# Three steps of the query softmax made by POOL in place of DVE, with a new order list, in an eight-image vision tower

## The chip, the cores and the metric

One core of a Trainium2 chip. The time is device microseconds of one execution. A measurement gives the median of several executions; the profile is of one more execution, with its own time. Five engines take part: PE (TensorE, matmul), DVE (VectorE), ACT (ScalarE), POOL (GpSimd) and SP (SyncE, which issues most transfers).

## The reference

Eight images of 64 channels x 64 x 64 pass through three blocks, each of them added to its input after a layer norm over the last axis of 64: an involution (a 3 x 3 filter computed per pixel), an attention block with its MLP, and an FFN with routed experts. The change lies in the attention. With `xm` of shape 8 images x 8 heads x 2048 tokens x 32:

```python
q = softmax(xm @ Wq, axis=-1)      # over the 4 values of a head and token
k = softmax(xm @ Wk, axis=-2)      # over the 2048 tokens
v = xm @ Wv
kv = einsum('bhnr,bhnd->bhrd', k, v)
qkv = einsum('bhnr,bhrd->bhnd', q, kv)
fx = qkv.reshape(b, n, 256) @ Wo + bo + x
out = gelu(layernorm(fx) @ W1 + b1) @ W2 + b2 + fx
```

The query softmax takes the largest of 4 values from each of them, an exponential, a sum over the 4, and a division.

## The kernel before, in words

Each image goes through four stages: A (involution and statistics of the first norm), B (attention), M (MLP), C (experts and output). A slot is one pass over the list `SLOT_ORDER` (line 123). In a slot stage A works on image s, B on s-1, M on s-2 and C on s-3 (`LAG`, line 72; a stage written with `+` is one image further back, with `-` one further on). Slots 3 to 7 hold all four stages. The list is written out by hand, and every engine runs its own entries of it in the order of the list, in one instruction stream; there is no scheduler. So the list only sets the order on each engine. What holds an engine back is a semaphore wait at the head of its stream, and everything behind that instruction on the same engine waits too.

The names that matter here, with their lines:

- The logits of queries and keys lie in `lg` (128 partitions x 2 x 32 rows x 32), queries at index 0. On DVE, `kmax` (844) takes the keys' largest value of each column, `qmax` (849) the queries' largest of 4 into `qrow` (852) and the difference (854), `kshift` (857) subtracts the keys' maximum, `pool` (877) sums the keys' exponentials, `qsum` (867) sums the queries' (870), takes a reciprocal (872) and multiplies (874). ACT makes the two exponentials (`qmax` 576, `kshift` 580). PE then turns the queries (`qt`, 1131), forms the keys' product (`pool`, 1109; `mix`, 1119; `mixt`, 1126) and applies it (`attend`, 1141).
- `mix` (884) and `mixt` (889) on DVE bring the keys' product into `khT`, `gT4` and `gmix`.
- The statistics of each norm are made by DVE (`stats`, 828, sixteen rows a call in two halves) and finished by POOL (`statistics`, 469, ten small instructions on 16 columns, the last of them a power, 494). `norm0` (503), `norm2` (528) and `norm3` (532) are these for the three norms, each in two halves, 0 and 1.
- POOL also makes three long kinds of instruction, on 1024 columns: in `norm0` the difference (508), in `z` (517) the product (521), in `fx` (523) the sum (525). DVE's `scale` (838) is a product on the same array between them.
- After `norm3` ACT applies the third norm in 16 activations a half (`apply3`, 595), rounds it (`split3`, 603), and DVE takes the rest (`split3`, 928). After `norm2` DVE applies the second (`apply2`, 912), ACT rounds (`split2`, 587), DVE takes the rest (922).
- `low` (943) on DVE is the rest of the rounded gelu; `regroup` (809), `filters` (821) and `conv` (802) belong to stage A, `ft` (934) and `z3t` (938) copy turned tiles.

POOL's entries in a slot are, in order: `B+ norm2 1`, `A+ norm0 1`, `B z 0`, `B z 1`, `M norm3 0`, `A norm0 0`, `B norm2 0`, `B fx 0`, `M norm3 1`, `B fx 1`.

Of the kernel before, what the change touches and what calls it, by code (L numbers as in the profile page):

```python
# [82 lines left out]
class Banks:  # L83
# [40 lines left out]
  C z3t 1, M w1 0 1, A conv 0, M w1 0 2, M ft 1, B+ split2 1, B+ norm2 1, M low 0, A conv 1, M w1 0 3, C z3t 2,  # L124
  A conv 2, M low 1, M w1 1 0, M w1 1 1, C z3t 3, B logits 0, A conv 3, M w2 0 0, M w2 0 1, C z3t 0, M low 2,
  M w1 1 2, M w1 1 3, M w2 0 2, B zt 1, A regroup 0, M ft 2, C wi 0, A filters 0 0, C wi 1, A filters 1 0,
  A prepare 0, M ft 3, M w2 0 3, B scale 1, M w1 2 0, A+ norm0 1, B z 0, B logits 1, C e1 0, A filters 0 1,
  M w2 1 0, A filters 1 1, B zt 2, A filters 0 2, C wi 2, A filters 1 2, B zt 3, M w1 2 1, B z 1, A regroup 1,
  M w2 1 1, M low 3, M stats3 0, A filters 0 3, A filters 1 3, M low 4, B logits 2, M w2 1 2, M w1 2 2,
  A regroup 2, M w2 1 3, A regroup 3, B logits 3, A regroup 4, A patches 0, A patches 1, C e2 0, A patches 2,  # L130
  A patches 3, M w1 2 3, A involve 0, M norm3 0, B kmax, A regroup 5, C e1 1, C wi 3, B qmax, A involve 1,
  B kshift, M w1 3 0, M w1 3 1, A norm0 0, A prepare 1, C e2 1, M w2 2 0, M stats3 1, C e1 2, A stats0 0,
  A patches 4, B pool, M w2 2 1, M w1 3 2, M w1 3 3, M low 5, C e1 3, A patches 5, C e2 2, A stats0 1, B qsum,
  B mix, C wi 4, A regroup 6, M low 6, B mixt, A patches 6, C wi 5, M w2 2 2, B norm2 0, B qt 0, M low 7,
  M apply3 0, B experts, M w2 2 3, B attend 0, B stats2 0, M w2 3 0, M w2 3 1, B attend 1, C e1 4, A prepare 2,
  C e2 3, B qt 1, B stats2 1, M w2 3 2, M stats3 2, M w2 3 3, M stats3 3, M split3 0, C e2 4, A regroup 7, B fx 0,
  C e1 5, A load, A involve 2, C wi 6, A stats0 2, C wi 7, B attend 2, C e2 5, C e1 6, A prepare 3, B- scale 0,
  B stats2 2, B attend 3, C e1 7, B stats2 3, C e2 6, A patches 7, C e2 7, A involve 3, M norm3 1, B apply2 0,
# [1124 lines left out]
```

## Time and profile before

| | |
|---|---|
| median of 3 executions | 756.59 us (756.37 to 761.07) |
| the profiled execution, its own time | 755.41 us |
| its span, first to last instruction | 753.6 us |
| busy share of the span: PE, DVE, ACT, POOL | 86%, 81%, 71%, 59% |
| chain that ended last, by engine | DVE 44%, PE 22%, ACT 11%, POOL 10% |

The span is the stretch that the profile shows; 1.81 us of the execution's time lie outside it. The share of an engine is its busy time over the whole span, start and end included, where few stages run. The chain that ended last is followed back from the last instruction, at each step to what released it. The times of the other views count from the start of the span.

### The profile page before, as it was taken

To read this page: it belongs to the slowest core of one execution; us is meant where nothing else is said; L and a number is where in the kernel's file an instruction comes from. 1 tells how busy PE (TensorE), PEld (TensorE's weight loads), DVE (VectorE), ACT (ScalarE), POOL (GpSimd) and SP (SyncE) were. 2 spreads that over 40 slices of the span, in tenths; PEclk is the share of its full clock that TensorE was granted. 3 is DMA by queue.
4 is the path that set the end of the run, shared out by engine and by line. 5 is a ranking of instruction groups with operands and counts; after the bars stand their busy time and mean duration, and the time that the engine had idled before them with its cause. 6 is when DMAs were issued, how large, how long until landed. Compare 5 with 4: busy or idle time off the path is not lost.

```text
span 753.6 us, 16903 instructions
## 1 busy us (share of the span) xinstructions
PE 650.2 (86%) x6201; PEld 457.9 (61%) x6201; DVE 611.7 (81%) x1486; ACT 538.3 (71%) x921; POOL 444.4 (59%) x650
## 2 busy tenths in 40 slices
PE   2667874986599999999999999999999879988887
PEld 0545752675367676767677767676766646654534
DVE  7776857998899989998999989998999878784311
ACT  1223332785589988898889888989898878789752
POOL 0066239828982898289918991889278942923300
PEclk9878777999699999999999999999999999999999
DMA  6241028000500061006100520052000300120223
GB/s 87 69 66 53 3 61 109 1 2 1 80 2 9 23 107 37 8 16 107 45 8 16 88 65 8 16 85 67 9 17 16 78 8 15 29 65 22 51 63 71
DMA packets 60982, 31.68 MB, mean 42 GB/s; under 512 B 42660, under 2 KB 55780, under 8 KB 60900
## 3 DMA queue, kind: packets, MB, share of 16 engines
q1 hardware_dynamic: 59628, 30.59, 21.3%
q8 instruction: 50, 0.82, 0.5%
q14 instruction: 32, 0.26, 0.1%
q10 hardware_dynamic: 1272, 0.01, 0.1%
HBM read 20.09 MB, written 10.50 MB: 41 GB/s over the span
## 4 chain that ended last, share of the span: by engine, by line
DVE 44%; PE 22%; ACT 11%; POOL 10%; issue 8%; SPq 3%; DMA 0%; ACTq 0%; DVEq 0%; POOLq 0%
DVE bn L830 6%; DVE ge_lo L945 6%; ACT normed L600 4%; POOL st L494 4%; DVE wide L823 3%; DVE zn L841 3%; PE psum L1146 3%; PE psum L1202 2%; SPq L355 2%; PE psum L1197 2%; DVE z L918 2%; DVE kmx L846 2%; PE psum L1209 2%; DVE kmx L879 2%; DVE y L806 2%
## 5 line engine op out<-in xcount | busy, mean ns | idle before, releaser
L484 POOL TENSOR_TENSOR st<-bn 128x16 f32<-128x16 f32 x48 | 28.1, 585 | 208.7 <-DVE bn L830 208.2
L494 POOL TENSOR_TENSOR st<-st,neg_half 128x16 f32<-128x16 f32 x48 | 141.9, 2956 | 3.8
L613 ACT ACTIVATE gelu<-psum,b_col 128x512 f32<-128x512 f32 x128 | 83.9, 683 | 17.7 <-PE psum L1170 11.5
L600 ACT ACTIVATE normed<-h,st 128x64 f32<-128x64 f32 x256 | 86.4, 427 | 0.8 <-POOL st L534 0.8
L945 DVE TENSOR_TENSOR ge_lo<-gelu,ge_hi 128x1024 f16<-128x1024 f32 x64 | 78.6, 1228 | 9.0 <-ACT ge_hi L618 8.4
L830 DVE BATCH_NORM_STATS2 bn<-h 128x6 f32<-128x64 f32 x512 | 70.1, 210 | 3.5 <-ACT h L562 3.1
L618 ACT ACTIVATE ge_hi<-gelu 128x1024 f16<-128x1024 f32 x64 | 67.6, 1057 | 5.9
L1202 PE MATMUL psum<-hid_b,ew 128*128 128x512 f32 x128 | 66.8, 606 | 2.8 <-ACT hid_b L626 2.7
L1197 PE MATMUL psum<-hid_a,ew 128*128 128x512 f32 x128 | 66.4, 602 | 0.3 <-ACT hid_a L622 0.3
L556 ACT ACTIVATE xpatch<-psum 108x512 f32<-108x512 f32 x64 | 36.3, 593 | 42.1 <-PE psum L1062 41.7
L1209 PEld LDWEIGHTS psum<-fo_w,hid_c 128*128 128x128 f32 x512 | 61.8, 192 | 0.8
L1209 PE MATMUL psum<-fo_w,hid_c 128*128 128x64 f32 x512 | 60.6, 271 | 0.0
L965 DVE TENSOR_TENSOR h<-psum,h 128x512 f32<-128x512 f32 x32 | 21.9, 687 | 47.2 <-PE psum L1209 47.0
L1183 PE MATMUL psum<-w_hi,ge_hi 128*128 128x64 f16 x512 | 56.3, 194 | 0.6 <-DVE ge_lo L945 0.6
L1183 PE MATMUL psum<-w_hi,ge_lo 128*128 128x64 f16 x512 | 56.3, 194 | 0.0
L1153 PE MATMUL psum<-ident,sp 128*128 128x128 f16 x512 | 40.7, 225 | 18.1 <-DVE sp L925 16.2
L1183 PE MATMUL psum<-w_lo,ge_hi 128*128 128x64 f16 x512 | 56.3, 194 | 0.0
L1169 PE MATMUL psum<-fT,w_hh 128*128 128x512 f16 x128 | 50.6, 395 | 4.6 <-ACT gelu L613 2.5
L1183 PEld LDWEIGHTS psum<-w_hi,ge_hi 128*128 128x128 f16 x512 | 47.9, 100 | 10.8 <-issue 5.1
L626 ACT ACTIVATE hid_b<-psum,ew 128x512 f32<-128x512 f32 x64 | 43.6, 681 | 12.7 <-PE psum L1197 12.7
L631 ACT ACTIVATE hid_c<-psum,ew 128x512 f32<-128x512 f32 x64 | 43.7, 682 | 12.6 <-PE psum L1202 11.9
L1183 PEld LDWEIGHTS psum<-w_lo,ge_hi 128*128 128x128 f16 x512 | 46.3, 99 | 8.5 <-issue 0.9
(208 smaller groups left out, 1833.8 us busy)
## 6 DMA issues: line engine op xcount, KB each, us to landing
ew<-expert_w SPq DMA_DIRECT2D x64, 129.0 KB, 2.0
out<-h SPq DMA_DIRECT2D x64, 128.0 KB, 2.4
xpad<-in_x SPq DMA_DIRECT2D x8, 288.0 KB, 5.5
xpad<-in_x SPq DMA_DIRECT2D x8, 272.0 KB, 4.3
xpad<-in_x SPq DMA_DIRECT2D x8, 256.0 KB, 6.6
expert_w<-sp SPq DMA_DIRECT2D x2, 1024.0 KB, 10.1
xpad<-in_x SPq DMA_DIRECT2D x8, 240.0 KB, 6.5
z3T<-in_constants SPq DMA_DIRECT2D x1, 134.0 KB
```

Of the source, the lines that this page charges most:

```text
L494: link(pool.tensor_tensor(s[:, 7, :], s[:, 6, :], neg_half[:, 0:HT], ALU.pow))
L600: ins = act.activation(u[:, t - HT * g, :], v[:, t, :], ACT.Identity, scale=s[:, 7, t:t + 1], bias=s[:, 1, t:t + 1])
L613: act.activation(gelu[:, u % 2, f, :], psum[:, b, :], ACT.Gelu, bias=b1_col[:, f:f + 1]).then_inc(freed[b], 1)
L618: act.activation(ge_hi[:, u % 3, :, :], gelu[:, u % 2, :, :], ACT.Copy).then_inc(ge_high, 1)
L631: act.activation(hid_c[:, :, :, SEGC * s:SEGC * s + SEGC], segment(psum[:, b, :]), ACT.Relu, bias=ew[:, s % WE_RING, LAYERS * HID + 1:LAYE ...
L830: ins = dve.bn_stats(bn[kind][:, t, :], ap[:, W * t:W * t + W])
L945: dve.tensor_tensor(ge_lo[:, u % 3, :, :], gelu[:, u % 2, :, :], ge_hi[:, u % 3, :, :], ALU.subtract).then_inc(ge_low, 1)
L1169: pe.matmul(psum[:, b, :], w1_hh[:, f], x, start=True, stop=False)
L1183: mm = pe.matmul(psum[:, b, W * t:W * t + W], g[:, u % 3, f, n:n + P], w[:, f, :], start=False, stop=(f == 1 and g is ge_lo), skip_group_c ...
L1197: pe.matmul(psum[:, b, :], ew[:, s % WE_RING, 0:HID], hid_a[:, s % 2, :], start=True, stop=True).then_inc(filled[b], 1)
L1202: pe.matmul(psum[:, b, :], ew[:, s % WE_RING, HID:2 * HID], hid_b[:, s % 2, :], start=True, stop=True).then_inc(filled[b], 1)
L1209: mm = pe.matmul(psum[:, b, W * k:W * k + W], hid_c[:, TPC * c + k, :, :].rearrange("p hh c -> p (hh c)"), fo_w[:, :], start=False, stop=T ...
```

## The change

POOL makes the difference, the sum and the product of the query softmax. DVE keeps the largest of 4 and the reciprocal. In place of one reduction over 4, POOL makes two additions: of pairs into `qT` (a tile that is free then), 512 columns, and of the two halves of a pair into `qrow`, 256 columns. One semaphore that counted five steps becomes six semaphores. The whole list is new; in it POOL gets `qmax`, `qsum` and `qnorm`.

```diff
+  M w1 2 2, M stats3 1, A patches 2, A regroup 4, A involve 0, M w1 2 3, B kmax, M norm3 0, M low 4, M w1 3 0,
+  A patches 3, B kshift, C e1 1, A patches 4, B qmax, M low 5, C e1 2, A regroup 5, M w1 3 1, M w2 2 0,
...
 # POOL
+            ql = lg[:, 0, :, :].rearrange("p t (h r) -> p t h r", r=KR)
+            pairs = qT[:, :, :].rearrange("p c n -> p (c n)").rearrange("p (t h r) -> p t h r", h=HEADS, r=2)
+            by_row = qrow[:, :, :].unsqueeze(3).to_broadcast([P, HR, HEADS, KR])
+            def qmax(im):
+                pool.wait_ge(q_max, im.i + 1)
+                pool.tensor_tensor(ql, ql, by_row, ALU.subtract).then_inc(q_diff, 1)
+            def qsum(im):
+                pool.wait_ge(q_exp, im.i + 1)
+                bank_b.full(pool, before(im), "attend", CHUNKS - 1)
+                pool.tensor_tensor(pairs, ql[:, :, :, 0:2], ql[:, :, :, 2:4], ALU.add).then_inc(q_half, 1)
+                pool.wait_ge(q_half, im.i + 1)
+                pool.tensor_tensor(qrow[:, :, :], pairs[:, :, :, 0], pairs[:, :, :, 1], ALU.add).then_inc(q_sum, 1)
+            def qnorm(im):
+                pool.wait_ge(q_inv, im.i + 1)
+                pool.tensor_tensor(ql, ql, by_row, ALU.mult).then_inc(q_norm, 1)
...
 # ACT, qmax
-                act.wait_ge(q_step, Q_STEPS * im.i + 2)
+                act.wait_ge(q_diff, im.i + 1)
...
 # DVE, qmax and qsum
-                dve.tensor_reduce(qrow[:, :, :], ql, AX.X, ALU.max).then_inc(q_step, 1)
-                dve.wait_ge(q_step, Q_STEPS * im.i + 1)
-                dve.tensor_tensor(ql, ql, qrow[:, :, :].unsqueeze(3).to_broadcast([P, HR, HEADS, KR]),
-                                  ALU.subtract).then_inc(q_step, 1)
+                dve.tensor_reduce(qrow[:, :, :], ql, AX.X, ALU.max).then_inc(q_max, 1)
...
-                dve.wait_ge(q_exp, im.i + 1)
-                dve.tensor_reduce(qrow[:, :, :], ql, AX.X, ALU.add).then_inc(q_step, 1)
-                dve.wait_ge(q_step, Q_STEPS * im.i + 3)
-                dve.reciprocal(qrow[:, :, :], qrow[:, :, :]).then_inc(q_step, 1)
-                dve.wait_ge(q_step, Q_STEPS * im.i + 4)
-                dve.tensor_tensor(ql, ql, qrow[:, :, :].unsqueeze(3).to_broadcast([P, HR, HEADS, KR]),
-                                  ALU.mult).then_inc(q_step, 1)
+                dve.wait_ge(q_sum, im.i + 1)
+                dve.reciprocal(qrow[:, :, :], qrow[:, :, :]).then_inc(q_inv, 1)
...
 # PE, qt
-                    pe.wait_ge(q_step, Q_STEPS * im.i + Q_STEPS)
+                    pe.wait_ge(q_norm, im.i + 1)
```

POOL's entries in a slot are now: `B+ norm2 0`, `B+ fx 0`, `M+ norm3 1`, `B+ fx 1`, `B+ norm2 1`, `A+ norm0 1`, `B z 0`, `M norm3 0`, `B qmax`, `B qsum`, `B z 1`, `B qnorm`, `A norm0 0`. Read as a ring these are the old ones in the old cyclic order, but for `z 1`, which went behind `norm3 0`, and the three new ones.

The two softmaxes on DVE, in a slot with all four stages, before (`kmx` first is `kmax`, the second is `pool`; `qrow` is `qmax` and `qsum`; `kmc`, `kmb` and the difference from `psum` are `kshift`; `ge_lo` is `low`; `bn` is `stats3 1` with `stats0 0`, then `stats0 1`):

```order
L846 TENSOR_REDUCE kmx<-lg 128x32
L819 COPY xrun<-xpad 128x432
L852 TENSOR_REDUCE qrow<-lg 128x256
L854 TENSOR_TENSOR lg<-lg,qrow 128x1024
L859 TENSOR_REDUCE kmc<-psum 32x1
L861 COPY kmb<-kmc 32x128
L864 TENSOR_TENSOR lg<-lg,psum 128x1024
L830 BN_STATS bn<-h_1 128x6 x16
L879 TENSOR_REDUCE kmx<-lg 128x32
L882 COPY ksum<-kmx 128x128
L945 TENSOR_TENSOR ge_lo<-gelu,ge_hi 128x1024
L830 BN_STATS bn<-h_1 128x6 x8
```

`qsum`'s three instructions stand right behind these, then `mix`. The same place now, from `kshift`'s last instruction on (`bn` here is `stats0 0` with `stats0 1`; `kinv` and `khT` are `mix`):

```order
L881 TENSOR_TENSOR lg<-lg,psum 128x1024
L872 TENSOR_REDUCE qrow<-lg 128x256
L956 TENSOR_TENSOR ge_lo<-gelu,ge_hi 128x1024
L839 COPY xrun<-xpad 128x432 x2
L890 TENSOR_REDUCE kmx<-lg 128x32
L893 COPY ksum<-kmx 128x128
L886 RECIPROCAL qrow<-qrow 128x256
L897 RECIPROCAL kinv<-psum 128x1
L898 COPY khT<-psum 64x32
L850 BN_STATS bn<-h_1 128x6 x16
```

`kshift` went ahead of `qmax`, with one `low` between `kmax` and it; `stats3 1` went ahead of `kmax`; the reciprocal and `mix` went ahead of `stats0`, and with the reciprocal its wait for POOL's sum.

POOL before, from the end of `norm0 1` over both `z` to the head of `norm3 0`:

```order
L513 TENSOR_TENSOR st<-st 128x16
L514 TENSOR_TENSOR st<-st 128x16
L521 TENSOR_TENSOR z<-zn,st 128x1024 x2
L484 TENSOR_TENSOR st<-bn 128x16
L485 TENSOR_TENSOR st<-bn 128x16
```

POOL now, from the end of `norm3 0` over the three new steps to the head of `norm0 0` (`lg` is `qmax` and `qnorm`, `qT` and `qrow` are `qsum`, `z` is `z 1`):

```order
L495 TENSOR_TENSOR st<-st,neg_half 128x16
L554 TENSOR_TENSOR st<-st 128x16
L530 TENSOR_TENSOR lg<-lg,qrow 128x1024
L535 TENSOR_TENSOR qT<-lg 128x512
L537 TENSOR_TENSOR qrow<-qT 128x256
L522 TENSOR_TENSOR z<-zn,st 128x1024
L541 TENSOR_TENSOR lg<-lg,qrow 128x1024
L485 TENSOR_TENSOR st<-bn 128x16
```

`norm0 0` stood right behind `norm3 0`; now five instructions stand between, three of which wait for DVE or ACT.

## Rows read from the trace of the kernel before

**Rows 1.** Busy time by stretch: start:end, length, then PE, PEld, DVE, ACT, POOL.

```profile
312.14:389.21 77.07, 74.99 (x770) 54.23 (x766) 71.39 (x174) 66.29 (x114) 55.59 (x80) 1.00 0.23 43
...
543.33:617.90 74.57, 67.94 (x686) 48.58 (x682) 63.63 (x156) 62.42 (x107) 57.05 (x80) 0.98 0.12 30
```

**Rows 2.** Groups by line, DVE, whole span: busy, mean ns, idle before.

```profile
L854 DVE TENSOR_TENSOR lg<-lg,qrow 128x1024 f32<-128x1024 f32 x8 | 9.8, 1225 | 0.3
L874 DVE TENSOR_TENSOR lg<-lg,qrow 128x1024 f32<-128x1024 f32 x8 | 9.8, 1224 | 0.3
...
L870 DVE TENSOR_REDUCE qrow<-lg 128x256 f32<-128x1024 f32 x8 | 9.6, 1203 | 0.0
```

**Rows 3.** Waits in one full slot (312.14 to 389.21): total, times, longest.

```profile
DVE sp L931 <- ACT sp L606: 1.6, 1, 1.6
...
PE psum L1122 <- DVE khT L887: 0.7, 1, 0.7
```

**Rows 4.** DVE in order of time from 312 us: start, duration, instruction, idle before.

```profile
312.05 1.22 DVE L852 TENSOR_REDUCE qrow<-lg 128x256 f32<-128x1024 f32 x1
313.31 1.22 DVE L854 TENSOR_TENSOR lg<-lg,qrow 128x1024 f32<-128x1024 f32 x1
...
318.70 1.92 DVE L879 TENSOR_REDUCE kmx<-lg 128x32 f32<-128x1024 f32 x1
...
320.81 1.22 DVE L945 TENSOR_TENSOR ge_lo<-gelu,ge_hi 128x1024 f16<-128x1024 f32 x1
...
324.19 1.75 DVE L872 RECIPROCAL qrow<-qrow 128x256 f32<-128x256 f32 x1
...
327.12 0.16 DVE L886 RECIPROCAL kinv<-psum 128x1 f32<-128x1 f32 x1
...
327.29 0.37 DVE L819 COPY xrun<-xpad 128x432 f32<-128x432 f32 x1
...
343.46 2.25 DVE L841 TENSOR_TENSOR zn<-zn,st 128x1024 f32<-128x1024 f32 x1
...
358.38 1.22 DVE L931 TENSOR_TENSOR sp<-normed,sp 128x1024 f16<-128x1024 f32 x1 [1.62 <-ACT sp L606]
...
377.11 1.21 DVE L841 TENSOR_TENSOR zn<-zn,st 128x1024 f32<-128x1024 f32 x1
...
399.01 1.10 DVE L830 BATCH_NORM_STATS2 bn<-h 128x6 f32<-128x64 f32 x8
```

**Rows 5.** POOL in order of time, the same slot.

```profile
323.20 0.24 POOL L484 TENSOR_TENSOR st<-bn 128x16 f32<-128x16 f32 x1
...
328.44 2.12 POOL L508 TENSOR_TENSOR zn<-h,st 128x1024 f32<-128x1024 f32 x1
330.63 1.28 POOL L509 TENSOR_TENSOR st<-st 128x16 f32<-128x16 f32 x1
...
337.04 0.23 POOL L484 TENSOR_TENSOR st<-bn 128x16 f32<-128x16 f32 x1 [1.07 <-DVE bn L830]
...
342.27 2.36 POOL L525 TENSOR_TENSOR h<-h,z 128x1024 f32<-128x1024 f32 x1
344.58 1.23 POOL L484 TENSOR_TENSOR st<-bn 128x16 f32<-128x16 f32 x1
...
350.80 0.22 POOL L534 TENSOR_TENSOR st<-st 128x16 f32<-128x16 f32 x1
...
374.24 1.90 POOL L521 TENSOR_TENSOR z<-zn,st 128x1024 f32<-128x1024 f32 x1
```

**Rows 6.** ACT in order of time, the same slot.

```profile
316.19 1.06 ACT L576 ACTIVATE lg<-lg 128x1024 f32<-128x1024 f32 x1
...
351.86 5.41 ACT L600 ACTIVATE normed<-h,st 128x64 f32<-128x64 f32 x16
```

**Rows 7.** Chain that ended last, slot 1: start, length, what.

```profile
80.53 1.22 DVE lg L854
82.69 1.23 DVE lg L864
```

More of the change, by code:

```diff
@@ L60 @@
 LN_STEPS = {0: 11, 2: 6, 3: 6}
-Q_STEPS, K_STEPS = 5, 5
+K_STEPS = 5
 ROW_NORMS = (3,)
@@ L123 @@
 SLOT_ORDER = """
[L124 to L138, printed above, removed]
@@ L139 @@
-  C out 0, A stats0 3, B split2 0, M apply3 1, C out 1, C out 2, M- ft 0, M split3 1, C out 3, B apply2 1, B fx 1,
-  B- zt 0, M- w1 0 0
+  M w1 0 0, B+ apply2 1, A conv 0, M w1 0 1, M ft 1, M low 0, B+ split2 1, A conv 1, B+ norm2 0, B logits 0,
+  M w1 0 2, A conv 2, M w1 0 3, C z3t 2, B+ fx 0, M low 1, C z3t 3, M w2 0 0, A regroup 0, M w1 1 0, A conv 3,
+  M+ norm3 1, M w1 1 1, B zt 1, M w2 0 1, C z3t 0, B+ fx 1, M ft 2, M low 2, M w1 1 2, M w2 0 2, A filters 0 0,
+  B+ norm2 1, M w2 0 3, C wi 0, C wi 1, M w1 1 3, M ft 3, A filters 1 0, B scale 1, A prepare 0, B logits 1,
@@ new lines @@
+  A+ norm0 1, A filters 0 1, C e1 0, M w1 2 0, M low 3, M w2 1 0, B zt 2, B z 0, A filters 1 1, C wi 2,
+  A regroup 1, A filters 0 2, M w2 1 1, B zt 3, M w1 2 1, A filters 1 2, M w2 1 2, A filters 0 3, M stats3 0,
+  B logits 2, A filters 1 3, M w2 1 3, A patches 0, A regroup 2, B logits 3, A patches 1, C e2 0, A regroup 3,
+  M w1 2 2, M stats3 1, A patches 2, A regroup 4, A involve 0, M w1 2 3, B kmax, M norm3 0, M low 4, M w1 3 0,
+  A patches 3, B kshift, C e1 1, A patches 4, B qmax, M low 5, C e1 2, A regroup 5, M w1 3 1, M w2 2 0,
@@ new lines @@
+  A regroup 6, M w2 2 1, A involve 1, B pool, A prepare 1, C e2 1, M w1 3 2, C wi 3, B qsum, B mix, M w1 3 3,
+  A stats0 0, C e2 2, A stats0 1, M w2 2 2, B mixt, A patches 5, A prepare 2, M low 6, A patches 6, C e1 3, B qt 0,
+  M low 7, C wi 4, C wi 5, M w2 2 3, A regroup 7, B experts, B attend 0, M apply3 0, M w2 3 0, B stats2 0, A load,
+  C e1 4, M w2 3 1, B attend 1, B stats2 1, M stats3 2, A involve 2, M w2 3 2, M w2 3 3, B qt 1, C e2 3,
+  B attend 2, M split3 0, C e1 5, B z 1, C e2 4, C e2 5, C wi 6, B- scale 0, B stats2 2, A patches 7, C wi 7,
@@ L141 @@
+  M stats3 3, A stats0 2, B qnorm, C e1 6, B attend 3, C e1 7, B stats2 3, B apply2 0, C e2 6, A stats0 3, C e2 7,
+  A involve 3, A prepare 3, B split2 0, A norm0 0, M apply3 1, C out 0, C out 1, M- ft 0, C out 2, M split3 1,
+  C out 3, B- zt 0, C- z3t 1
 """
@@ L293, in tower_kernel @@
         z_ready, scale_ready, zn_ready = sem("z_ready"), sem("scale_ready"), sem("zn_ready")
-        q_step, k_step, q_exp, k_exp = sem("q_step"), sem("k_step"), sem("q_exp"), sem("k_exp")
+        k_step, q_exp, k_exp = sem("k_step"), sem("q_exp"), sem("k_exp")
+        q_max, q_diff, q_half, q_sum, q_inv, q_norm = [sem(n) for n in ("q_max", "q_diff", "q_half", "q_sum", "q_inv", "q_norm")]
         fx_added, n2_ready, hi2, lo2 = sem("fx_added"), sem("n2_ready"), sem("hi2"), sem("lo2")
@@ L535, in norm3 @@
                 assert link_count[3] == (g + 1) * LN_STEPS[3]
-            slots(pool, {"norm0": norm0, "z": first_norm, "norm2": norm2, "fx": fx, "norm3": norm3})
+            slots(pool, {"qmax": qmax, "qsum": qsum, "qnorm": qnorm, "norm0": norm0, "z": first_norm, "norm2": norm2, "fx": fx, "norm3": norm3})
         @block.scalar
@@ L867, in qsum @@
             def qsum(im):
-                ql = lg[:, 0, :, :].rearrange("p t (h r) -> p t h r", r=KR)
-                dve.wait_ge(q_exp, im.i + 1)
-                dve.tensor_reduce(qrow[:, :, :], ql, AX.X, ALU.add).then_inc(q_step, 1)
-                dve.wait_ge(q_step, Q_STEPS * im.i + 3)
-                dve.reciprocal(qrow[:, :, :], qrow[:, :, :]).then_inc(q_step, 1)
-                dve.wait_ge(q_step, Q_STEPS * im.i + 4)
-                dve.tensor_tensor(ql, ql, qrow[:, :, :].unsqueeze(3).to_broadcast([P, HR, HEADS, KR]),
-                                  ALU.mult).then_inc(q_step, 1)
+                dve.wait_ge(q_sum, im.i + 1)
+                dve.reciprocal(qrow[:, :, :], qrow[:, :, :]).then_inc(q_inv, 1)
             def pool(im):
```

## The prediction

> **What bounds the kernel now.** I read the busy times by stretch first. In a slot with all four stages PE is busy 74.99 of 77.07 us, DVE 71.39, ACT 66.29, POOL 55.59 [rows 1]. The reader is to see that no engine has much room, and that POOL, which gets the work, has the most. PE's figure is a floor too: with every idle moment of PE gone a slot would still take 75.0 us.
>
> Next I read the waits of such a slot [rows 3]. They are short. DVE's longest is 1.6 us, for ACT at `split3`, so `split3` is where DVE meets another engine. That is the place to follow from one image to the next in the rows by time, and it gives a ring:
>
> - DVE runs from `split3 1`, at 358.38 us, to the end of `stats0 1`, at 400.1 us: 41.7 us with hardly a gap [rows 4].
> - POOL then runs `norm0 0`, `norm2 0`, `fx 0`, `norm3 1`. One slot earlier this was 323.20 to 351.02 us, 27.8 us, of which 1.07 us was a wait for DVE [rows 5].
> - ACT starts `apply3 1` 0.8 us later, at 351.86 us, and it takes 5.41 us [rows 6]. ACT's rounding follows, and DVE's `split3 1` starts 6.5 us after `apply3 1` did [rows 4].
>
> With 0.2 us between `stats0 1` and `norm0 0` this adds up to 77.0, the slot. The ring holds only 1.9 us of waiting (1.07 and 0.8), which is all that a quicker DVE outside it could win here.
>
> The rows of DVE and POOL must be read beside each other for one more thing. POOL's `fx` ran from 342.27 to 344.63 us; DVE's `scale`, started at 343.46, took 2.25 us where the other `scale` took 1.21. When it was at work, a POOL instruction of 16 columns took 1.23 us where its twin took 0.24 [rows 4, 5]. So a DVE instruction with both sources in SBUF and a POOL instruction don't run together: the later one waits for the earlier one's end.
>
> **What the change takes away.** Per image DVE loses a difference (1.225 us), a sum (1.203) and a product (1.224), 3.65 us [rows 2]. Times 8 that is 29 us of busy time. It is no gain by itself: what counts is the ring above, and in it only the difference goes (1.2 us), since sum and product stood behind `stats0 1`. The new order puts the reciprocal (1.75 us), `mix` (0.2, from 0.16 for its first instruction) and one more `regroup` (0.37) ahead of `stats0 1` [rows 4]. DVE's part of the ring is then 41.7 - 1.2 + 1.75 + 0.2 + 0.3 = 42.75 us, before any new wait.
>
> **What it adds.** POOL's product `z` took 1.90 us for 1024 columns with one source spread over many, and `fx` with two whole sources 2.36 [rows 5]. The difference and the product with `qrow` spread over 4 lie between these; I take 1.9, since `z` is the like kind. The two additions have no row. From below each costs as a small instruction, 0.24 us; from above as a whole `fx`, 2.36; by a line between the two, 512 columns take 1.3 us and 256 take 0.75 [rows 5]. I take the line. POOL is busy 5.9 us longer per image, 61.5 of 77: still no bound by itself.
>
> The Trainium skill, page GPSIMD Engine Reference, section 4.1 Engine selection, says that for two-source elementwise work POOL is about half as fast as DVE. This trace shows less of a gap, 1.90 us against 1.21 for the same shape. By the page's factor the difference would take 2.4 us instead of 1.9, and the wait below would be 0.5 us longer for it.
>
> **The new wait.** DVE now waits for POOL's sum before the reciprocal, and `mix`, `stats0` and all of DVE's stream stand behind it. I count from the end of DVE's largest of 4. DVE goes on with `low` (1.22 us), two `regroup` (0.7), the keys' sum (1.92) and its copy (0.2), 4.0 us [rows 4]. POOL's difference comes behind `low`, which has both sources in SBUF and starts first: it runs from 1.2 to 3.1 us. ACT's exponential (1.06 us) ends at 4.15 [rows 6], the two additions at 6.2. So DVE waits 2.2 us. The wait is 1.0 us if POOL should not have to wait for `low`, 2.7 with 2.36 us for the difference, and 4.9 if both additions cost as a whole `fx`.
>
> The product on POOL needs no time of its own. The reciprocal ends at 8.0 us, POOL is at `z 1` till then, the product ends at 10, and `norm0 0`, behind it, waits for `stats0 1` until 10.2 anyway. If that cover were gone, `norm0 0` would start later by as much, on the ring.
>
> PE's `mix` waited 0.7 us for DVE's `khT` before [rows 3]. `khT` comes at 8.2 us now, when PE has just done the keys' product; I leave it at 0.7.
>
> **POOL's part of the ring.** Without the 1.07 us wait it is 26.75 us. Of these 0.2 are a `norm0` difference that took 2.12 instead of 1.90, and two times 1.0 are small instructions held by a DVE instruction (1.28 and 1.23) [rows 5]. Free of such holds it is 24.5 us, and L is what they cost in the new order: between 0 and 2.25 (as before) or more. I estimate where they fall from the new order and the durations above. `scale 0` lands inside the long power of `norm2 0`, which holds nothing. `apply2 0` reaches the small instructions of `norm3 1`: one hold of 1.0 us. I take L = 1.0.
>
> **The sum.** DVE 42.75, wait 2.2, POOL 24.5, ACT 6.5 and hand-overs of 0.2 make 76.2 us; with L 77.2 against 77.07. There are six distances between the softmaxes of images 1 and 7, the last of them 74.57 us long [rows 1] with the same POOL part: 6 x 0.13 = +0.8 us. In slot 1 the ring isn't closed yet and the keys' chain sets the pace. There `qmax`'s two instructions stood ahead of `kshift` (1.22 each, the second at 80.53, the key difference at 82.69) [rows 4, 7]. 2.4 us less about 0.3 for PE's turn, uncovered then, is -2.1 us. At the end of the kernel the keys' chain is shorter and the queries' longer by about 1 us each; I take 0. That is 755.41 + 0.8 - 2.1 = 754.1 for an execution like the profiled one. The median lies 1.2 us above that execution: 755.
>
> **The rivals.** *Faster: the sum is in time.* POOL gets hold of its difference before `low`, and the holds fall into the powers (L = 0). For it speaks that in the old order a full slot has few holds. Against it, `low` has nothing to wait for and stands first. The ring would be 76.2 - 1.2 = 75.0, also PE's floor: 6 x -2.07 - 2.1 = -14.5, 742 us at the utmost. Halfway in the slot, 75.6 us, is -8.8 - 2.1, 746 us, and that I take as its time.
>
> *Slower: holds on the ring.* POOL's `norm2 0` and `norm3 1` meet `scale 0` and `apply2 0` with their small instructions, not with their powers. Each meeting costs 1.0 us, and `apply2` is two instructions, so L = 3.2. The slot is 79.4: 6 x 2.33 - 2.1 = +11.9, 768 us. It decides from L = 2.5 on (6 x 1.6 - 2.1 = +7.5). For it speaks that two of four chances were hit before; against it, that a shift of 1 us takes them apart. The Trainium skill, page Perfetto Trace Analysis, section Optimizing Scalar/DVE Operations, warns that moving operations between these two might not help, since they share a read port. The 2.25 us `scale` agrees; the rule gives no time of its own.
>
> **How the numbers follow.** A measurement of this kernel can tell about 1% from no change, so 749 to 764 counts as the same. The forecast, that DVE's freed time turns into waits on the ring, has 0.42. The faster rival has 0.34: it needs only L and the wait to be a microsecond smaller together. The slower has 0.24. The forecast's own range is 749 to 763. With the larger part of both rivals the range is 743 to 767; PE's floor stands at its lower end.
>
> **What would show it.** Right: DVE busy about 67.7 us in a full slot, POOL 61 to 62, DVE waiting about 2 us at the reciprocal and 3 to 6 us at `split3`, the slot within 1 us of 77. Wrong: DVE's waits at `split3` gone with PE near 75 (the faster rival), or POOL's 16-column instructions of `norm2 0` and `norm3 1` at 1.2 us (the slower one). A PE clock under 1.00 in full slots would be a cause that I haven't counted.

## The result, and the profile after

The changed kernel takes 753.34 us (median of 18 executions, 751.17 to 756.17). The kernel before, on the same chips, takes 758.16 us (18 executions, 755.34 to 763.70). The ratio is 0.9933, 95% interval 0.9915 to 0.9951: a small gain, short of 1%. The profiled execution has a span of 751.9 us, against 753.6 before. The page says of it:

```profile
PE 650.6 (87%) x6201; PEld 455.0 (61%) x6201; DVE 604.2 (80%) x1462; ACT 536.9 (71%) x921; POOL 493.9 (66%) x682
...
DVE 32%; POOL 20%; PE 20%; ACT 16%; issue 9%; DMA 1%; SPq 1%; POOLq 0%; ACTq 0%; DVEq 0%
```

POOL's share of the chain that ended last doubled, from 10 to 20%, and DVE's fell from 44 to 32. DVE lost three instructions per image, 29 us in all by [rows 2], but only 7.5 us of its busy time (611.7 before). Why, the rows of one slot tell.

The same stretches as [rows 1], cut at the start of DVE's largest of 4 (length, then PE, PEld, DVE, ACT, POOL):

```profile
314.44:392.04 77.60, 75.37 (x768) 53.80 (x767) 69.84 (x171) 66.03 (x115) 62.72 (x85) 1.00 0.23 43
392.04:468.35 76.31, 75.08 (x768) 53.84 (x767) 71.12 (x170) 66.02 (x115) 61.51 (x85) 1.00 0.24 43
544.67:617.98 73.31, 67.17 (x682) 47.20 (x681) 64.99 (x153) 62.33 (x107) 60.54 (x86) 1.00 0.13 31
```

A full slot fell from 77.07 to 76.31 us, but for one of 77.60. PE is now busy for all but 1.23 us of a slot, so little is left to win here.

DVE from the largest of 4 to the end of the statistics, in order of time [rows 4 before]:

```profile
392.04 1.22 DVE L872 TENSOR_REDUCE qrow<-lg 128x256 f32<-128x1024 f32 x1
393.17 1.23 DVE L956 TENSOR_TENSOR ge_lo<-gelu,ge_hi 128x1024 f16<-128x1024 f32 x1
394.32 2.48 DVE L839 COPY xrun<-xpad 128x432 f32<-128x432 f32 x2
396.73 1.95 DVE L890 TENSOR_REDUCE kmx<-lg 128x32 f32<-128x1024 f32 x1
398.71 0.54 DVE L893 COPY ksum<-kmx 128x128 f32<-128x128 f32 x1
399.20 1.75 DVE L886 RECIPROCAL qrow<-qrow 128x256 f32<-128x256 f32 x1
...
400.99 2.11 DVE L850 BATCH_NORM_STATS2 bn<-h 128x6 f32<-128x64 f32 x16
```

And POOL beside it [rows 5 before]:

```profile
393.33 2.94 POOL L530 TENSOR_TENSOR lg<-lg,qrow 128x1024 f32<-128x1024 f32 x1
397.44 1.04 POOL L535 TENSOR_TENSOR qT<-lg 128x512 f32<-128x512 f32 x1 [1.17 <-ACT lg L596]
398.55 0.62 POOL L537 TENSOR_TENSOR qrow<-qT 128x256 f32<-128x256 f32 x1
399.13 1.90 POOL L522 TENSOR_TENSOR z<-zn,st 128x1024 f32<-128x1024 f32 x1
401.04 2.01 POOL L541 TENSOR_TENSOR lg<-lg,qrow 128x1024 f32<-128x1024 f32 x1
403.24 0.23 POOL L485 TENSOR_TENSOR st<-bn 128x16 f32<-128x16 f32 x1 [0.19 <-DVE bn L850]
```

The reader is to see two things. POOL's difference (line 530) came 0.16 us behind `low` (956) and took 2.94 us in place of 2.0 (2.01 in e2 below, where nothing held it): it was held. While it ran, DVE's two `regroup` copies (839) took 2.48 us, where one took 0.37 before [rows 4]. They were held in turn, and their time counts as busy. So DVE shows no wait ahead of the reciprocal: its own stream reaches it at 399.20, and POOL's sum was done at 399.17.

What sets such a slot? In the view of the chain that ended last (start, length, what), the slot before from 389.12 us:

```profile
400.11 1.13 DVE qrow L870
401.27 1.76 DVE qrow L872
403.06 1.23 DVE lg L874
...
404.50 1.09 PE psum L1122 x16
```

And the slot now from 392.04 us:

```profile
393.33 2.95 POOL lg L530
396.30 1.06 ACT lg L596
...
415.66 1.13 PE psum L1157 x4
...
427.42 1.11 DVE bn L850 x8
```

Before, the chain went through DVE's sum, reciprocal and product to PE's `mix`, and no POOL instruction stood in it. Now it goes through POOL's `norm3 0` and difference to ACT's exponential, along ACT's stream to PE's `attend`, and back to DVE. POOL's part of the ring of the prediction, `norm0 0` to `norm3 1`, is in neither. The end of `norm3 1` (554), with ACT beside it, tells that it had time to spare:

```profile
427.49 0.22 POOL L554 TENSOR_TENSOR st<-st 128x16 f32<-128x16 f32 x1
```

```profile
427.28 1.05 ACT L612 ACTIVATE sp<-z 128x1024 f16<-128x1024 f32 x1
428.23 5.41 ACT L620 ACTIVATE normed<-h,st 128x64 f32<-128x64 f32 x16
```

POOL was done at 427.71, but ACT was at its rounding of the second norm (612) and began `apply3 1` (620) 0.52 us later. The chain is inferred and follows one path at each step, so a path that is shorter by some tenths of a microsecond doesn't show in it.

In the slot of 77.60 us the chain does go through the ring, and one thing more stands there. POOL's power of `norm3 1` (495) and DVE's `apply2 0` (929), first in that slot, then in the next:

```profile
347.03 4.04 POOL L495 TENSOR_TENSOR st<-st,neg_half 128x16 f32<-128x16 f32 x1
351.15 0.99 POOL L554 TENSOR_TENSOR st<-st 128x16 f32<-128x16 f32 x1
...
424.50 2.91 POOL L495 TENSOR_TENSOR st<-st,neg_half 128x16 f32<-128x16 f32 x1
```

```profile
347.10 1.21 DVE L929 TENSOR_TENSOR z<-z,st 128x1024 f32<-128x1024 f32 x1
...
358.71 1.23 DVE L942 TENSOR_TENSOR sp<-normed,sp 128x1024 f16<-128x1024 f32 x1 [2.44 <-ACT sp L626]
...
424.70 1.21 DVE L929 TENSOR_TENSOR z<-z,st 128x1024 f32<-128x1024 f32 x1
...
434.76 1.23 DVE L942 TENSOR_TENSOR sp<-normed,sp 128x1024 f16<-128x1024 f32 x1
```

With `apply2 0` 0.07 us behind the power's start, the power took 1.13 us longer and line 554 another 0.77; with 0.20 us between them nothing was held, though power and `apply2` ran side by side. The boundary is sharp, but not to be had from these starts. In the second profile of this kernel (e10 below) the two stood 0.07 us apart again, the power took its 2.91 us, and the slot 76.42:

```profile
346.73 2.91 POOL L495 TENSOR_TENSOR st<-st,neg_half 128x16 f32<-128x16 f32 x1
```

```profile
346.80 1.22 DVE L929 TENSOR_TENSOR z<-z,st 128x1024 f32<-128x1024 f32 x1
```

Over all profiles of this text, `apply2` began 0.06 or 0.07 us behind a power five times, and four times the power took 4.04 or 4.05 us. Where `apply2` came 0.10 to 0.40 us behind it, the power was never held.

Where the span's 1.70 us came from, cut at the starts of `kmax`, which keeps its place better than `qmax`:

| | before | after |
|---|---|---|
| start of the second `kmax` | 156.01 | 156.50 (+0.49) |
| second to eighth, six distances | 459.94 | 456.37 (-3.57) |
| eighth `kmax` to the end | 137.65 | 139.03 (+1.38) |

### The profile page after: what moved, and what is told of

Same layout as the page of the kernel before. It is cut to its first block, busy times and chain, and to the rows that moved or that the text cites. A ratio compares the mean times of both kernels' runs of the same rounds, so it can differ in the third digit from the quotient of the medians.

```text
span 751.9 us, 16895 instructions
## 1 busy us (share of the span) xinstructions
PE 650.6 (87%) x6201; PEld 455.0 (61%) x6201; DVE 604.2 (80%) x1462; ACT 536.9 (71%) x921; POOL 493.9 (66%) x682
## 4 chain that ended last, share of the span: by engine, by line
DVE 32%; POOL 20%; PE 20%; ACT 16%; issue 9%; DMA 1%; SPq 1%; POOLq 0%; ACTq 0%; DVEq 0%
POOL st L495 7%; ACT normed L620 5%; DVE bn L850 4%; PE psum L1220 4%; DVE wide L843 4%; DVE ge_lo L956 3%; PE psum L1213 3%; PE psum L1208 3%; DVE xrun L839 2%; DVE y L826 2%; DVE sp L936 2%; POOL st L513 2%; DVE zn L861 2%; POOL lg L530 2%; ACT gelu L633 2%
## 5 line engine op out<-in xcount | busy, mean ns | idle before, releaser
L495 POOL TENSOR_TENSOR st<-st,neg_half 128x16 f32<-128x16 f32 x48 | 143.6, 2992 | 3.8
L485 POOL TENSOR_TENSOR st<-bn 128x16 f32<-128x16 f32 x48 | 19.7, 411 | 147.9 <-DVE bn L850 147.3
L633 ACT ACTIVATE gelu<-psum,b_col 128x512 f32<-128x512 f32 x128 | 86.6, 683 | 7.5 <-PE psum L1181 7.3
L1208 PE MATMUL psum<-hid_a,ew 128*128 128x512 f32 x128 | 68.0, 616 | 2.6 <-ACT hid_b L646 1.8
L1164 PE MATMUL psum<-ident,sp 128*128 128x128 f16 x512 | 38.0, 224 | 25.9 <-DVE sp L936 23.1
L1164 PEld LDWEIGHTS psum<-ident,sp 128*128 128x128 f16 x512 | 32.2, 100 | 33.9 <-DVE sp L936 24.0
```

The lines of the kernel that those rows point to most:

```text
L495: link(pool.tensor_tensor(s[:, 7, :], s[:, 6, :], neg_half[:, 0:HT], ALU.pow))
L633: act.activation(gelu[:, u % 2, f, :], psum[:, b, :], ACT.Gelu, bias=b1_col[:, f:f + 1]).then_inc(freed[b], 1)
L1164: mm = pe.transpose(o[:, P * k:P * k + P], src[:, TPC * c + k, :], ident16[:, :])
L1208: pe.matmul(psum[:, b, :], ew[:, s % WE_RING, 0:HID], hid_a[:, s % 2, :], start=True, stop=True).then_inc(filled[b], 1)
```

## The experiments

My theory at this point: the slot is the ring of the prediction (DVE, POOL, ACT), and what a change does to it is its length plus the holds that it moves onto POOL's part. The rival: the new list, or DVE's busy time, does it. In the table a distance is from one start of the largest of 4 to the next. The first four runs shared a chip with the kernel before at 760.98 us, the next four at 760.15, the last three at 759.19.

| run | median | ratio to before, 95% interval | full slots |
|---|---|---|---|
| changed kernel | 753.34 | 0.9933 (0.9915 to 0.9951) | 76.3, one 77.6 |
| e1_list_only | 792.27 | 1.0429 (1.0383 to 1.0476) | 80.4 to 84.7 |
| e2_old_list | 800.19 | 1.0531 (1.0495 to 1.0567) | 83.4 |
| e3_diff_dve | 751.95 | 0.9891 (0.9858 to 0.9923) | 75.93 |
| e4_early_apply | 767.81 | 1.0112 (1.0083 to 1.0141) | 77.6 to 77.7 |
| e5_z_waits | 749.75 | 0.9880 (0.9840 to 0.9919) | 75.93 |
| e6_sum_dve | 783.50 | 1.0328 (1.0282 to 1.0375) | 78.9 to 83.7 |
| e7_product_dve | 789.12 | 1.0393 (1.0346 to 1.0441) | 82.4 to 82.9 |
| e8_before_again | 763.76 (one) | - | 77.05 |
| e9_product_late | 759.70 | 1.0019 (0.9998 to 1.0040) | 76.9 |
| e10_after_again | 754.03 | 0.9943 (0.9917 to 0.9968) | 76.3 |
| e11_z_waits_again | 750.33 | 0.9893 (0.9862 to 0.9923) | 75.92 |

**The list alone (e1_list_only).** The new list; all three steps on DVE where `qmax` and `qsum` stand.

```diff
-            slots(pool, {"qmax": qmax, "qsum": qsum, "qnorm": qnorm, "norm0": norm0, "z": first_norm, "norm2": norm2, "fx": fx, "norm3": norm3})
+            slots(pool, {"norm0": norm0, "z": first_norm, "norm2": norm2, "fx": fx, "norm3": norm3})
...
+                dve.tensor_tensor(ql, ql, qrow[:, :, :].unsqueeze(3).to_broadcast([P, HR, HEADS, KR]),
+                                  ALU.subtract).then_inc(q_diff, 1)
...
+                dve.tensor_reduce(qrow[:, :, :], ql, AX.X, ALU.add).then_inc(q_sum, 1)
...
+                dve.tensor_tensor(ql, ql, qrow[:, :, :].unsqueeze(3).to_broadcast([P, HR, HEADS, KR]),
+                                  ALU.mult).then_inc(q_norm, 1)
```

> The new list, but DVE makes the whole query softmax again (difference, sum and product; POOL has none of the three steps). Ring theory (a slot is as long as the way from DVE's split3 1 over stats0 1, POOL's norm0 0 to norm3 1 and ACT's apply3 1 back): in the changed kernel the reciprocal starts 6.0 us after the end of the largest of 4; here difference 1.2, low 1.2, two regroup 0.65, keys' sum and copy 2.1 and the sum 1.15 make 6.3, and the product adds 1.2 behind the reciprocal, so stats0 1 ends about 1.5 us later and a full slot takes 77.4 to 77.8 us instead of 76.3; whole 758 to 763 us. Order theory (the list made the gain, POOL's work is indifferent): slot 76.3, whole 753. Busy theory (a slot follows DVE's busy time): 3.65 us more per image, slot about 80, whole above 775.

Slots of 80.4 to 84.7 us, 792 us. That the list makes the gain is wrong. So was the ring theory's price: three steps of 3.65 us cost up to 8 us a slot. In the slot from 404.85 us the end of `stats0 1` came 3.3 us later after the largest of 4 than in the changed kernel, and behind it stood six held instructions of `norm0 0`, `norm2 0` and `norm3 1`, some 6 us; `apply3 1` waited 5.0 us for POOL. I had counted the length and not the holds. This run doesn't tell against the busy theory, which had given slots of about 80 and over 775 us; e3 and e9 do.

**The offload alone (e2_old_list).** The old list with the three POOL steps put into it; `norm3 0`, the product and `norm0 0` behind the sum.

```diff
...
+  A patches 3, M w1 2 3, A involve 0, B kmax, A regroup 5, C e1 1, C wi 3, B qmax, A involve 1,
+  B kshift, M w1 3 0, M w1 3 1, A prepare 1, C e2 1, M w2 2 0, M stats3 1, C e1 2, A stats0 0,
+  A patches 4, B pool, M w2 2 1, M w1 3 2, M w1 3 3, M low 5, C e1 3, A patches 5, C e2 2, A stats0 1, B qsum, M norm3 0, B qnorm, A norm0 0,
...
```

> POOL makes the three steps as in the changed kernel, but in the list of the kernel before, with POOL's norm3 0, qnorm and norm0 0 put behind qsum and nothing else moved. Ring theory: POOL's norm0 0 now stands behind the sums, norm3 0 and the product, and starts about 3 us later than before after stats0 1; a full slot takes 78 to 79.5 us, whole 763 to 772. Order theory: as the kernel before, 77.1 and 757. Busy theory: DVE 3.65 us freer per image, slot 74 to 75 and whole 735 to 742.

Slots of 83.4 us, 800 us: the direction was right, the size not. `norm0 0` began 5.2 us behind the end of `stats0 1` (429.09 against 423.90), where I had given about 3. POOL stood idle 10.1 us before the difference, then the power of `norm3 0` took 3.92 us and two small instructions of `norm3 1` 1.27 and 1.29; DVE waited 7.8 us at `split3`. Neither half pays by itself in the places tried. They cost 4.3 and 5.3%, and together they gain 0.7%.

**The difference back on DVE (e3_diff_dve).** All else as changed.

```diff
-            def qmax(im):
-                pool.wait_ge(q_max, im.i + 1)
-                pool.tensor_tensor(ql, ql, by_row, ALU.subtract).then_inc(q_diff, 1)
...
 # DVE, qmax
+                dve.wait_ge(q_max, im.i + 1)
+                dve.tensor_tensor(ql, ql, qrow[:, :, :].unsqueeze(3).to_broadcast([P, HR, HEADS, KR]),
+                                  ALU.subtract).then_inc(q_diff, 1)
```

> The changed kernel with the difference alone back on DVE, right behind the largest of 4; POOL keeps the sum and the product, the list is unchanged. Ring theory with holds: in the changed kernel POOL's difference takes 2.94 us, since low holds it for 1.1, and it holds the two regroup on DVE for 1.8 us in turn. Here the difference is done 1.2 us after the largest instead of 3.1, the exponential starts when ACT gets to it, 0.75 us earlier, and POOL's sum is there about 0.8 us earlier, although DVE is busy 1.2 us more per image. Full slot 75.4 to 75.9 us, whole 748 to 751: faster than the changed kernel. Busy theory: 1.2 us slower per slot, whole 760. Order theory: 753.

At the upper end of what the ring theory had: every slot 75.92 to 75.94 us. The reciprocal stands 6.3 us behind the largest of 4 in place of 7.2, and the two copies take 0.67 us again. The slot gains only 0.4 of these 0.9 us. What it lost is the path through POOL's difference, for which ACT's exponential had waited 0.8 us: in a full slot of e3 the chain has no POOL instruction at all. The slot, then ten microseconds of the end:

```profile
389.33:465.26 75.93, 74.87 (x768) 53.81 (x767) 69.44 (x172) 65.98 (x115) 59.06 (x84) 1.00 0.23 44
...
620.00:630.00 10.00, 8.57 (x31) 4.29 (x30) 3.50 (x5) 4.79 (x7) 3.37 (x2) 0.53 0.05 13
```

So the difference, the one step whose move shortens DVE's work in the ring, is the one that POOL should not have in this list. Yet the span was 752.9 us: the end behind the last largest of 4 took 138.76 us, against 133.92. The second line tells why: a granted clock of 0.53. What stood ahead of it, on POOL, DVE and PE:

```profile
619.47 1.90 POOL L522 TENSOR_TENSOR z<-zn,st 128x1024 f32<-128x1024 f32 x1
```

```profile
619.62 1.83 DVE L892 COPY ksum<-kmx 128x128 f32<-128x128 f32 x1
```

```profile
621.50 0.58 PE L1126 MATMUL psum<-ones_col,ksum 128*128 128x1 f32 x2 [1.43 <-DVE ksum L892]
...
623.79 0.63 PE L1179 MATMUL psum<-fT,w_hh 128*128 128x512 f16 x1
```

POOL's `z 1` began 0.15 us ahead of DVE's copy of the keys' sum, which took 1.83 us (median of the eight: 0.28). PE paused for it, and came back at the lower of its two levels, 1.2 GHz: the matmul of 0.38 us took 0.63 until 630 us. The six times of this kernel lie at 749.2 to 750.4 and at 753.5 to 754.7.

**`apply2 0` earlier (e4_early_apply).** To put DVE's two-input instructions among the small ones of `norm3 1`.

```diff
-  M stats3 3, A stats0 2, B qnorm, C e1 6, B attend 3, C e1 7, B stats2 3, B apply2 0, C e2 6, A stats0 3, C e2 7,
+  M stats3 3, A stats0 2, B apply2 0, B qnorm, C e1 6, B attend 3, C e1 7, B stats2 3, C e2 6, A stats0 3, C e2 7,
```

> The changed kernel with DVE's apply2 0 moved ahead of attend 3 and stats2 3, so that it runs about 2 us earlier, against the small instructions of POOL's norm3 1 and not inside its power; work unchanged. Hold theory: two small POOL instructions are held 1.0 us each, ACT's apply3 1 starts 1.5 us later in every full slot, slots 77.0 to 77.8 us (as the one slot of 77.60 in the changed kernel's profile, where the power itself was held), whole 757 to 761. Rival (holds don't matter, DVE's order does): ACT's rounding of the second norm comes 2 us earlier, slot 76.3 or less, whole 750 to 753.

```profile
430.03 1.08 POOL L488 TENSOR_TENSOR st<-st,neg_half 128x16 f32<-128x16 f32 x1
431.07 1.30 POOL L490 TENSOR_TENSOR st<-st,factor 128x16 f32<-128x16 f32 x1
```

Two held, 1.9 us over the 0.22 each of their like; `apply3 1` waited 1.44 us, `split3 1` 2.44, as in the odd slot above, and the slots are 77.6. The ring's part came as expected. The whole, 767.8, is above what I gave, because the first distance is 83.3 us in place of 77.9 and the end 3.6 us longer, which I had not thought of.

**The difference on DVE, `z 1` behind the copy (e5_z_waits).**

```diff
                 pool.wait_ge(zn_ready, 2 * im.i + (g + 1))
+                if g == 1:
+                    pool.wait_ge(k_step, K_STEPS * im.i + 4)
```

> The changed kernel with the difference back on DVE, and POOL's second z (L522) made to wait for DVE's copy of the keys' sum, which in the profile of the kernel without that wait comes 0.14 us ahead of z in most slots (395.42 against 395.56) and 0.15 us behind it in the last (619.62 against 619.47). There the copy took 1.83 us in place of 0.27, PE paused 1.43 us, and for the next 10 us the granted clock was 0.5. Theory: that race sets whether the kernel's times fall at 749.2 to 750.4 or at 753.5 to 754.7 (both groups were there). With the wait the copy takes 0.23 to 0.28 in every slot, the clock stays at 1.0 from the fifth slot to 700 us, the six distances stay at 75.9, and all runs lie at 748 to 751. Rival: the fall of the clock has another cause, and the two groups remain, 4 us apart. Second rival: z, later by some 0.15 us, makes norm0 0 later by as much in each slot, and the whole comes to 750 to 752.

The copy takes at most 0.50 us now, and the end 134.62 us in place of 138.76. The best kernel of the study, with e11 below: 12 executions from 747.0 to 753.0, none at 753.5 or more, where three of six were. It did not go as far as I said: the copy was to take 0.28 at most, four of the 12 lie above 751, and the profile still has 0.83 of the clock from 610 to 620 us. The hold was one cause of a fall at the end, not the only one.

**The sum alone, the product alone back on DVE (e6_sum_dve, e7_product_dve).**

```diff
 # e6: DVE, qsum, ahead of the reciprocal (POOL has no qsum)
+                dve.wait_ge(q_exp, im.i + 1)
+                dve.tensor_reduce(qrow[:, :, :], ql, AX.X, ALU.add).then_inc(q_sum, 1)
 # e7: DVE, qsum, behind the reciprocal (POOL has no qnorm)
+                dve.wait_ge(q_inv, im.i + 1)
+                dve.tensor_tensor(ql, ql, qrow[:, :, :].unsqueeze(3).to_broadcast([P, HR, HEADS, KR]),
+                                  ALU.mult).then_inc(q_norm, 1)
```

> The changed kernel with the sum alone back on DVE (one reduction in place of POOL's two additions). Length theory: the reduction took 1.20 us on DVE before, the copy of the keys' sum gets back the 0.3 that POOL's addition held it, so the reciprocal starts 0.9 later; of that 0.4 is the slack of a slot of 76.3, so slots of 76.8 to 77.2 and 756 to 760 us. Rival, from the run with no step on POOL, whose slots were 80 to 84.7 though the three steps are 3.7 us of DVE work: a later statistics step on DVE lets norm0's small instructions on POOL meet DVE's instructions with two inputs, each of which holds one by 1.0 to 1.3 us, so slots of 78.5 or more and over 768 us.

> The changed kernel with the product alone back on DVE, right behind the reciprocal. Length theory: DVE's statistics behind it start 1.2 us later, POOL loses 2.0 us that lay beside DVE's reciprocal and statistics, 0.4 of it is slack: slots of 77.0 to 77.4, 757 to 761 us. Rival: as for the sum, holds on POOL's small instructions, slots of 78.5 or more and over 768 us. A third outcome, slots of 76.3 as before, would show the product hidden on DVE as well.

Both rivals were right about the size, by far: by the medians, one instruction of 1.2 us costs 30 and 36 us. In e7 their cause is right too, in e6 in some slots only. In e7 the slot from 403.74 us can be added up. POOL's part of the ring, with each held instruction:

```profile
418.50 3.84 POOL L495 TENSOR_TENSOR st<-st,neg_half 128x16 f32<-128x16 f32 x1
...
430.27 1.08 POOL L493 TENSOR_TENSOR st<-st 128x16 f32<-128x16 f32 x1
431.43 1.08 POOL L494 TENSOR_TENSOR st<-st,factor 128x16 f32<-128x16 f32 x1
...
438.07 1.27 POOL L486 TENSOR_TENSOR st<-bn 128x16 f32<-128x16 f32 x1
439.31 1.29 POOL L487 TENSOR_TENSOR st<-bn 128x16 f32<-128x16 f32 x1
...
441.63 1.31 POOL L493 TENSOR_TENSOR st<-st 128x16 f32<-128x16 f32 x1
```

Over 2.91 for the power and 0.22 to 0.24 for the others that is 5.8 us. With the product's 1.2 it makes 7.0; the slot is 6.6 longer, 82.88 against 76.31, so 0.4 was to spare. In e6 the slot of 83.7 us from 324.82 has six such instructions, and that of 78.9 from 408.48 has none in the ring. There the two copies took 4.19 us: with no sum between them `z 1` follows the difference at once, and the copies were held by both:

```profile
412.67 2.04 POOL L522 TENSOR_TENSOR z<-zn,st 128x1024 f32<-128x1024 f32 x1
```

```profile
410.76 4.19 DVE L832 COPY xrun<-xpad 128x432 f32<-128x432 f32 x2
```

So the keys' sum reached PE 1.3 us later. PE stood idle for 1.3 us and went on at a lower granted clock:

```profile
417.00:423.00 6.00, 5.94 (x28) 3.03 (x29) 5.21 (x22) 3.58 (x6) 2.72 (x5) 0.72 0.07 22
```

The same run of matmuls behind that pause took 5.3 us, against 3.7 in the changed kernel. The chain of this slot goes from the copies over the keys' sum to PE; DVE's own sum stands behind that and isn't in it. The 2.6 us by which such a slot is longer are thus the pause and the clock (1.3 and 1.6, of which 0.3 were to spare). Neither theory had that path.

**The product on DVE, three steps later (e9_product_late).** Behind `stats0 1` and `mixt`.

```diff
-  A stats0 0, C e2 2, A stats0 1, M w2 2 2, B mixt, A patches 5, A prepare 2, M low 6, A patches 6, C e1 3, B qt 0,
+  A stats0 0, C e2 2, A stats0 1, M w2 2 2, B mixt, B qnorm, A patches 5, A prepare 2, M low 6, A patches 6, C e1 3, B qt 0,
```

> The product alone on DVE as in the run before, but three steps later on DVE: behind the statistics step 1 and the mixing of the heads (gmix), no longer between the reciprocal and the statistics. DVE does the same work as in that run, 789 us and slots of 82.9. Holds theory: of those 6.6 us over a slot of the changed kernel 1.2 were the product itself and some 5.9 were POOL instructions that DVE's two-input instructions held, since POOL's norm0 0 began later against them; with the statistics at their old place norm0 0 meets none of them, TensorE waits up to 0.9 us for the product (it wants it at 406.0 in the changed kernel's fifth slot, and gets it at 406.9), and slots are 76.3 to 77.5, the whole 752 to 761. Rival: DVE's busy time is what counts, and the product costs the same wherever it stands: slots over 80, over 775 us.

```profile
394.50:471.40 76.90, 75.13 (x768) 53.83 (x767) 71.81 (x171) 66.12 (x115) 60.09 (x84) 1.00 0.23 43
```

The same work on the same engine, 29 us less than in e7. So it is not DVE's busy time. It is the place of `stats0 1` against POOL's `norm0 0`. The product's own 1.2 us are off the ring here too, so it is the rows of e7, and not this run, that tell the length (1.2) from the holds (5.8). The price that stays, 0.6 us a slot, goes with PE's wait for the product, 1.6 us in that slot where I gave 0.9; the chain of the slot goes through the product.

**The kernel before, a second profile (e8_before_again).**

> The kernel before, unchanged, for a second profile. Its times lie in two groups, near 757.3 (mean granted clock 0.949) and near 761 (0.945). Theory: the upper group has one more stretch of about 10 us in which TensorE stands at the lower of its two levels, after a pause of PE, at a place where the profile shown has the higher level; the six distances between the query maxima stay at 77.0 to 77.1. Rival: the difference is spread over the slots, and each is some 0.5 us longer. A profile in the lower group tells nothing between them.

Neither theory. The ring repeats: the four full distances are 77.05, 77.05, 77.07 and 77.04. Of the 8.3 us by which this span is longer, 5.8 lie ahead of the second `kmax` (161.80 against 156.01), 1.2 in the next distance and 1.3 in the last. What I expected for e10 below puts all 8.3 ahead of the third maximum; it is 7.0 there. So what sets these two profiles apart is made where few stages run, and a span compares two kernels to a few microseconds only. Why the times lie in two groups stays open.

**The changed kernel and the best one, once more, on one chip (e10_after_again, e11_z_waits_again).**

> The changed kernel unchanged, beside the version with the difference on DVE and the wait ahead of z on the same chip. Two profiles of the kernel before were 8.3 us apart by the third query maximum and 0.0 behind it. Theory: so it is here too; from the third maximum to the eighth the new profile repeats 380 us (five distances, 76.3 each but for one or two of 77.6 where norm3 1's power is held), and what differs from 751.9 lies ahead of the third maximum or in the odd slot; 751 to 756 us. Rival: the ring itself varies from run to run, all five distances by 0.3 us or more.

> The version with the difference on DVE and the wait ahead of z, unchanged, on the same chip as the changed kernel. Its distances are 75.93 against 76.3 to 77.6, five of them 1.9 to 3.2 us less in all; the whole therefore 748 to 751 where the changed kernel is at 751 to 756, with no overlap of the medians' intervals. Rival: the scatter of the first two slots covers it, and the two medians lie within 1.5 us.

The changed kernel's ring repeats too, with 76.29, 76.42, 76.31 and 76.31; the slot of 77.60 wasn't there. So it comes and goes from one execution to the next. Two of its 12 times, 757.35 and 758.54, lie above the rest; no profile fell on one, and what they are stays open. On this chip the best version has 750.33 us and the changed kernel 754.03. The intervals of their ratios to the kernel before just overlap (0.9862 to 0.9923, 0.9917 to 0.9968), which is less than I had asked for; but no execution of the best one (749.09 to 751.60) reaches the lowest of the changed kernel (751.87). Of the 3.7 us between the medians its four full slots show 1.6 (303.7 against 305.3).

## Why the prediction was right

755 was forecast and 753.3 measured, inside the range, and within 1% as the likeliest case said. The lengths held. Which path sets a slot was only half right. That the total came out was in part luck: from the profiled execution before to the one after, the head, the six distances and the end were to give -2.1, +0.8 and 0 us, and gave +0.5, -3.6 and +1.4, so -1.7 stands where -1.3 was forecast.

- *The ring.* Right in its lengths. From `split3 1` to `split3 1`, 358.71 to 434.76 us: DVE 44.39 to the end of `stats0 1`, 0.14, POOL 24.47, 0.52, ACT 6.53, together 76.05. Predicted: 44.95, 24.5, 6.5 and 0.2. But the 0.52 us is not a hand-over, it is what POOL had to spare while ACT rounded. The ring sets the slot when holds fall on it (the 77.60, e4, e7); the others of 76.3 are set by another path that is longer by less than 1 us. That the two lie so close made the sum a good forecast, and nothing in the prediction had shown that they would.
- *The path before.* Wrong. The 0.8 us ahead of `apply3 1` was ACT's rounding as well (line 592, from 350.89 us, 1.06 us long), which had waited for DVE's `apply2`, and the chain of a full slot ran through the query softmax. So "in it only the difference goes" is true of the ring and not of that path: sum and product lay on it.
- *L, the holds.* The mis-sized term. I took 1.0 us per slot; it was 0 in all full slots of both profiles but one, and about 1.9 in that one. With this, 0.6 us less on DVE and 0.5 more between the engines, the ring is 76.05 where I had 77.2. The faster rival had named L = 0, but its other half, the sum in time for POOL to get ahead of `low`, did not happen.
- *The new wait.* Right in time, wrong in form. The difference ended 3.0 us behind the largest of 4 (3.1), the exponential 4.1 (4.15), the sum 5.9 (6.2). The two additions cost 1.04 and 0.62 us, a little under the line drawn between `fx` and a small instruction. But DVE did not wait 2.2 us at the reciprocal. It spent 2.1 us in copies that POOL held. I had reckoned that only DVE instructions with two sources in SBUF are held. Hence the signs that I gave are wrong too: DVE's busy time is 71.1 and not 67.7, and `split3` waits 0 to 2.4 us and not 3 to 6. DVE's freed time did not turn into waits, as the forecast said, but for the larger part into held instructions. The step that failed there is "DVE's own work 4.0 us".
- *The product hidden.* Right, by a hair: it ended at 403.05, `stats0 1` at 403.10. The cost that I gave if that cover were gone, "later by as much", is too low: e7 shows 1.2 us of delay at this place making 6.6.
- *POOL's busy time.* 61.5 predicted, 61.5 measured.
- *The head, -2.1 us.* Wrong: +0.5 by the second `kmax`. I read it from one profile, and two profiles of the same kernel differ by 5.8 us there. One profile doesn't give such a term a sign. *The end, 0:* +1.4, of the same kind.
- *The six distances, +0.8 us.* -3.6, for the most part by L.
- *From the profiled execution to the median, +1.2 us.* It rested on three executions. With 18 the median lies 2.75 us above it. So of the 4.8 us between the medians 3.6 can be shown in the ring; the rest lies within the scatter of the head.

The slower rival was right as a mechanism and fell only by place: its 79.4 us slot is what e7 and the longer slots of e6 pass, with `stats0 1` moved by 1.2 us and more. That the changed kernel stays clear of it is a matter of a microsecond or so. The Trainium skill, page Perfetto Trace Analysis, section Optimizing Scalar/DVE Operations, warns that a move between these two engines might not help since they share a read port. For the difference the runs agree (75.93 us a slot without its move, 76.3 with it); for the sum and the product, each 30 us or more dearer on DVE in this list, they don't.

## What to carry to other kernels

An operation moved from DVE to POOL is to be priced by what each holds of the other, not by its duration alone: look in the trace for the small POOL instructions at 1.0 to 1.3 us in place of 0.22, and for DVE copies that take several times their own time. In a kernel whose stages close a ring over DVE and POOL, 1 us at the wrong place can cost 6, and the same work three steps later almost nothing; so try the place, and the parts of a change one by one, since here the part that looked best was the one to undo. A loop of waits that adds up to the slot isn't yet what sets the slot: read the chain of one full slot beside it, before and after. Compare the ring slot by slot, since the whole time has a scatter of its own.
